# Attention and routed experts on one core: logits on column tiles, maxima in another bank, the bias on GpSimd, and a rewritten stretch between attention and experts

**Trace summary.** The page is one execution under the profiler, slowest core; times in us unless marked ns, Lnnn a source line. Parts: engine busy times, 40 slices in busy tenths (PEclk is TensorE's granted clock), DMA queues, the critical chain, the costliest instruction groups (busy, mean ns, idle before and its releaser), DMA issues.

```text
span 612.2 us, 21949 instructions
## 1 busy us (share of the span) xinstructions
PE 531.8 (87%) x8237; PEld 442.1 (72%) x8238; DVE 432.9 (71%) x1254; ACT 307.3 (50%) x672; POOL 346.1 (57%) x777
## 2 busy tenths in 40 slices
PE   3769999999999999999999999996009899899882
PEld 1347778888888888888888888775009788888882
DVE  3579666777888888787676767767617677777771
ACT  1425455555555556656555555343007666666661
POOL 7642544456567576576576666664503555565654
PEclk8669999999999999999999999999558999999997
DMA  6801340120120220220220210000121222222210
GB/s 177 222 2 35 99 131 26 32 63 25 54 69 11 69 67 13 67 60 19 67 58 19 64 50 20 20 20 15 55 56 40 64 70 66 66 70 70 62 54 13
DMA packets 53577, 34.60 MB, mean 57 GB/s; under 512 B 6034, under 2 KB 50910, under 8 KB 53488
## 3 DMA queue, kind: packets, MB, share of 16 engines
q1 hardware_dynamic: 47680, 24.65, 15.0%
q0 software_dynamic: 4352, 8.53, 4.2%
q10 hardware_dynamic: 1456, 0.19, 0.2%
HBM read 24.22 MB, written 9.65 MB: 55 GB/s over the span
## 4 chain that ended last, share of the span: by engine, by line
PE 55%; issue 19%; POOL 11%; DVE 8%; DMA 3%; SPq 2%; ACT 1%; POOLq 1%; ACTq 0%; DVEq 0%
PE PS L1080 13%; POOL out L459 8%; PE PS L1052 8%; PE PS L1035 7%; PE PS L1065 7%; PE PS L1022 5%; PE PS L1107 4%; PE PS L1124 2%; DMA ctxp<-in_ctx 2%; DVE nm L552 2%; DVE st L486 2%; PE PS L1016 1%; PE PS L1043 1%; PE PS L1119 1%; POOL carrier L449 1%
## 5 line engine op out<-in xcount | busy, mean ns | idle before, releaser
L878 ACT ACTIVATE shared<-PS 104x768 f32<-104x768 f32 x128 | 103.7, 810 | 88.1 <-PE PS L1065 88.0
L552 DVE TENSOR_REDUCE nm<-PS 128x8 f32<-128x616 f32 x128 | 102.3, 799 | 39.5 <-PE PS L1035 28.7
L1052 PE MATMUL PS<-xT,kbd 32*104 32x128 f32 x1536 | 117.9, 285 | 0.0
L1035 PE MATMUL PS<-kbd,xT 32*128 32x308 f32 x512 | 103.8, 482 | 0.0
L459 POOL DMA_INDIRECT out<-res,tin x72 | 75.0, 1042 | 30.2 <-issue 30.2
L1052 PEld LDWEIGHTS PS<-xT,kbd 32*104 32x104 f32 x1536 | 90.8, 167 | 0.1
L559 DVE RECIPROCAL rinv<-PS 128x128 f32<-128x128 f32 x64 | 61.3, 958 | 28.2 <-PE PS L1080 27.3
L393 POOL CAST nm<-nm 128x16 bf16<-128x16 f32 x64 | 13.3, 207 | 120.2 <-DVE nm L552 115.2
L422 POOL DMA_INDIRECT rows<-X,pos_i x64 | 66.7, 1042 | 16.7 <-issue 8.3
L1065 PEld LDWEIGHTS PS<-moving,pairsel 128*104 128x104 bf16 x768 | 56.3, 128 | 15.2 <-issue 12.5
L1065 PE MATMUL PS<-moving,pairsel 128*104 128x128 bf16 x768 | 66.9, 224 | 0.0
(11 more groups left out here) (206 smaller groups left out, 1088.9 us busy)
## 6 DMA issues: line engine op xcount, KB each, us to landing
ctxq<-in_ctx SPq DMA_DIRECT2D x32, 154.0 KB
tin<-rows SPq DMA_DIRECT2D x72, 66.0 KB, 1.9
X<-in_x SPq DMA_DIRECT2D x8, 512.0 KB, 6.9
ctxp<-in_ctx SPq DMA_DIRECT2D x16, 154.0 KB
ctxq<-in_ctx SPq DMA_DIRECT2D x16, 104.0 KB
ctxq<-in_ctx SPq DMA_DIRECT2D x16, 102.0 KB
out<-res,tin POOLq DMA_INDIRECT x72, 2.4
w2n<-in_ew SPq DMA_DIRECT2D x1, 1024.0 KB, 6.1
```

Source lines behind the costliest of these rows:

```text
L552: nc.vector.tensor_reduce(nm[:, b % 2, 2 * u * GH:2 * (u + 1) * GH].rearrange("p (g i) -> p g i", g=2), PS[:, 0:2, 0:GK].rearrange("p g (i ...
L878: nc.scalar.activation(PT[:, b % 2, 2 * u:2 * u + 2, :], PS[0:CR, 2 + 2 * u:4 + 2 * u, 0:CH * P], ACT.Exp, scale=float(1.0 / np.sqrt(HD))) ...
L1035: ins = nc.tensor.matmul(PS[:, v, 0:GK].rearrange("p (i k) -> p i k", k=SK), xT[r, q % 2, j * P:(j + 1) * P], kbd[r, q % 2, j, :, 0:SK], s ...
L1052: nc.tensor.matmul(PS[0:CR, 2 + g, c * P:(c + 1) * P], kbd[r, q % 2, j].rearrange("p i k -> p (i k)")[:, c * CR:(c + 1) * CR], xT[r, q % 2 ...
```

**Timings so far.**

| | before |
|---|---|
| time, median of 3 runs (lowest to highest) | 615.35 us (614.8 to 616.57) |
| profiled execution: its own time / span | 613.96 us / 612.2 us |
| TensorE, VectorE, ScalarE, GpSimd busy | 531.8, 432.9, 307.3, 346.1 us |
| 200 to 300 us (attention): TensorE, VectorE, GpSimd busy | 100.00, 80.70, 65.02 us of 100 |
| 425 to 435 us: TensorE, VectorE busy, granted clock | 3.36, 8.85 us of 10, 0.76 |
| 435 to 445 us: TensorE, VectorE busy, granted clock | 0.00, 4.22 us of 10, 0.50 |
| 445 to 455 us: TensorE, VectorE busy, granted clock | 0.00, 0.17 us of 10, 0.50 |
| 455 to 465 us: TensorE busy, granted clock | 6.96 us of 10, 0.53 |
| 465 to 475 us: TensorE busy, granted clock | 10.00 us of 10, 1.00 |

**Reference program.**

```python
# x (64, 128, 128), ctx (64, 77, 128); 16 heads of 8; 8 experts, D = 128, F = 256
x = x + tanh(g_x) * (attention(query=layernorm(x), key=ctx, value=ctx, mask) @ Wo.T + bo)
h = layernorm(x) * gamma + beta
shared = silu(h @ q(sw1).T) @ q(sw2).T            # q(): weights to -1, 0, 1 times a scale
probs = softmax(h @ router_w.T)                   # 8 experts
gate = one_hot(argmax(probs)) * max(probs)
routed = sum_e gate[e] * (silu(h @ q(ew1[e]).T) @ q(ew2[e]).T)
x = x + tanh(g_f) * (shared + routed)
```

**Change tried.** Four things are changed together.

- Logits: in the attention the router's weights, padded from 8 to 32 columns, are the stationary operand in four column tiles, and the four sequences' `hq` move through them at the same time. That gives logits by expert in bank 6; ScalarE copies them and TensorE transposes them into bank 7. The two last groups have the old orientation, with 32 columns.
- Maxima: the transposed maxima go into bank 2, one of the banks that the pairs' scores use next, instead of bank 6. They wait for the exponentials of the sequence before and no longer for the copies of bank 6.
- Bias: the bf16 matmul that added the output bias, and the splitting of the bias ahead of it, are gone; GpSimd adds the bias to X, once for each sequence, ahead of splitting the maxima.
- The stretch behind the attention: the pipeline ends two iterations earlier, and the last sequences, the last three groups and the weight transposes have a new order and other banks. The paddings' places are known before the tables are made; one padding is stored early, four go through SyncE's queue and four through ScalarE's. Five rows' stores move ahead of the last `root`. The last two experts' weights are copied after the tables, and TensorE gets 56 matmuls of 512 columns whose output nobody reads.

```diff
...
-RK = LG + 4 * 8
+RK = LG
...
+LAST_SUMS, LAST_PROJ, LAST_RANKS, LAST_LOGITS = 4, 5, 0, 1
+SP_PADS = 4
...
-        RWT = sb("RWT", [P, E])
+        RWT = sb("RWT", [P, GR])
+        lgT = sb("lgT", [P, P])
...
@@ -274,12 +277,13 @@
                     sp.dma_start(w2n[:, E], A["sw2"][:, :]).then_inc(ffw_in, 16)
             sp.wait_ge(lists_ready, 1)
-            sp.wait_ge(tables_ready, 1)
-            for e in range(NE):
+            sp.dma_start(A["rows"][E * REGION:E * REGION + P, :], padding[:]).then_inc(pads_out, 16)
+            sp.wait_ge(pads_known, 1)
+            for e in range(SP_PADS):
                 row = sp.value_load(pad_row_i[0:1, e:e + 1], min_val=0, max_val=E * REGION)
                 sp.dma_start(A["rows"][bass.ds(row, P), :], padding[:]).then_inc(pads_out, 16)
-
+            sp.wait_ge(tables_ready, 1)
             for k in range(PAYS):
                 sp.wait_ge(sorted_out[k], 16 * B // PAYS)
             sp.wait_ge(pads_out, 16 * NE)
...
+            def add_bias(b):
+
+                if b == 0:
+                    pool.wait_ge(bd_ready, 1)
+                pool.wait_ge(xn_ready, b // QB + 1)
+                nc.gpsimd.tensor_tensor(X[:, b, 0:D], X[:, b, 0:D], bo[:], ALU.add).then_inc(bias_added, 1)
+
...
                 if b < B:
+                    add_bias(b)
                     split_max(b)
                 if b == 0:
                     build_lists()
+            for b in range(B - 4 * QB + 1, B - 3 * QB + 2):
+                store_rows(b)
             root(NQ - 1, 0)
             root(NQ - 1, 1)
-            for b in range(B - 4 * QB + 3, B):
+            for b in range(B - 3 * QB + 2, B):
                 store_rows(b)
...
-            def split_bias():
-
-                step(nc.vector.tensor_copy(bo_part[:, 0], bo[:]))
...
-            split_bias()
+            step(nc.vector.tensor_copy(RWT[:, 0:E], PS[:, 4, 0:E]), rw_copied)
...
@@ -555,16 +557,18 @@
             def normalise(b):
+                bank = 7 if b < B - 1 else LAST_SUMS
                 dve.wait_ge(pv_done, b + 1)
-                nc.vector.reciprocal(rinv[:], PS[:, 7, P:2 * P]).then_inc(rinv_done, 1)
+                nc.vector.reciprocal(rinv[:], PS[:, bank, P:2 * P]).then_inc(rinv_done, 1)
                 dve.wait_ge(rinv_done, b + 1)
                 ge(dve, proj_done, b)
-                nc.vector.tensor_tensor(oT[:], PS[:, 7, 0:P], rinv[:], ALU.mult).then_inc(o_ready, 1)
+                nc.vector.tensor_tensor(oT[:], PS[:, bank, 0:P], rinv[:], ALU.mult).then_inc(o_ready, 1)
             def residual(b):
                 dve.wait_ge(proj_done, b + 1)
+                dve.wait_ge(bias_added, b + 1)
                 xb = X[:, b, 0:D]
-                nc.vector.tensor_tensor(xb, xb, PS[:, 7, 2 * P:3 * P], ALU.add).then_inc(x1_done, 1)
+                nc.vector.tensor_tensor(xb, xb, PS[:, 7 if b < B - 1 else LAST_PROJ, 2 * P:3 * P], ALU.add).then_inc(x1_done, 1)
                 dve.wait_ge(x1_done, b + 1)
...
@@ -694,22 +700,28 @@
                     normalise(t - 2)
+            read_ranks(NQ - 3, LAST_RANKS)
+            take_place(NQ - 3)
             finish_rows(NQ - 3)
-            for e in (0, 1, 2):
-                keep_wT(e)
-            for q, bank, copies in ((NQ - 2, 7, (3, 4)), (NQ - 1, 1, (7, 8))):
+            normalise(B - 1)
+            residual(B - 2)
+            aggregate(B - 2)
+            residual(B - 1)
+            aggregate(B - 1)
+            for q, between, behind in ((NQ - 2, (0,), (1, 2, 3, 4, 5)), (NQ - 1, (6,), ())):
                 dve.wait_ge(logits_done, q - (NQ - 3))
-                best_logit(q, bank)
+                best_logit(q, LAST_LOGITS)
                 mark_equals(q)
                 choose(q)
-                for e in copies:
+                for e in between:
                     keep_wT(e)
-                read_ranks(q, 0 if q == NQ - 2 else 7)
+                read_ranks(q, LAST_RANKS)
+                if q == NQ - 1:
+                    nc.vector.tensor_copy(pad_row_i[:, 0:E], free_row[:, 0]).then_inc(pads_known, 1)
                 take_place(q)
                 finish_rows(q)
-                if q == NQ - 2:
-                    for e in (5, 6):
-                        keep_wT(e)
+                for e in behind:
+                    keep_wT(e)
...
-            step(nc.vector.tensor_copy(pad_row_i[:, 0:E], free_row[:, 0]), tables_ready)
+            step(nc.vector.tensor_scalar(tile_row[:], tile_f[:], float(E * REGION), None, ALU.min), tables_ready)
+
+            for e in (7, 8):
+                keep_wT(e)
...
+            def copy_lgT(q):
+                act.wait_ge(lgT_psum, q + 1)
+                nc.scalar.copy(lgT[:], PS[:, 6, 0:P]).then_inc(lgT_copied, 1)
...
                 ge(act, shifted, 2 * b)
-                nc.scalar.copy(moving[0:PARTS * H, :], PS[0:PARTS * H, 6, 0:P]).then_inc(moving_ready, 1)
+                nc.scalar.copy(moving[0:PARTS * H, :], PS[0:PARTS * H, 2, 0:P]).then_inc(moving_ready, 1)
...
-            for t in range(B + 3):
+            for t in range(B + 1):
                 q, j = t // QB, t % QB
-                if 2 <= t < B + 2:
+                if j == 0 and q >= 3:
+                    copy_lgT(q - 3)
+                if t >= 2:
...
                     scale_w2(t - QUANT - 2 * NE - 2)
+            make_h(NQ - 2, 0)
+            make_h(NQ - 2, 1)
+            exps(B - 1, 0)
+            exp_logits(NQ - 3)
             copy_h(NQ - 2)
             exp_logits(NQ - 2)
             make_h(NQ - 1, 0)
             make_h(NQ - 1, 1)
             copy_h(NQ - 1)
             exp_logits(NQ - 1)
+            act.wait_ge(pads_known, 1)
+            for e in range(SP_PADS, E):
+                row = act.value_load(pad_row_i[0:1, e:e + 1], min_val=0, max_val=E * REGION)
+                act.dma_start(A["rows"][bass.ds(row, P), :], padding[:]).then_inc(pads_out, 16)
             def copy_tileT(g, k):
...
                 pe.wait_ge(nm_split, b + 1)
-                misc_free(b)
-                nc.tensor.matmul(PS[0:PARTS * H, 6, 0:P], nm3[:], identb[:], start=True, stop=True).then_inc(nmT_psum, 1)
+                ge(pe, exp_done, 2 * b)
+                nc.tensor.matmul(PS[0:PARTS * H, 2, 0:P], nm3[:], identb[:], start=True, stop=True).then_inc(nmT_psum, 1)
...
+                bank = 7 if b < B - 1 else LAST_SUMS
                 pe.wait_ge(exp_done, 2 * b + 2)
-                ge(pe, o_ready, b)
-                ge(pe, x1_done, b)
+                if b < B - 1:
+                    ge(pe, o_ready, b)
+                    ge(pe, x1_done, b)
...
@@ -1100,14 +1128,13 @@
             def project(b, logits_of=None, ranks_of=None):
+                bank = 7 if b < B - 1 else LAST_PROJ
                 pe.wait_ge(o_ready, b + 1)
-                ge(pe, x1_done, b)
-                if b == 0:
-                    pe.wait_ge(bo_ready, 1)
-                nc.tensor.matmul(PS[:, 7, 2 * P:2 * P + D], oT[:], WVO[:], start=True, stop=False)
-                ins = nc.tensor.matmul(PS[:, 7, 2 * P:2 * P + D], onesb[:], bo3[:], start=False, stop=True)
+                if b < B - 1:
+                    ge(pe, x1_done, b)
+                ins = nc.tensor.matmul(PS[:, bank, 2 * P:2 * P + D], oT[:], WVO[:], start=True, stop=True)
                 if logits_of is not None:
-                    ins = logits()
+                    ins = logits(logits_of)
                 if ranks_of is not None:
                     rank_rows(ranks_of, 7).then_inc(ranks_psum, 1)
                 ins.then_inc(proj_done, 1)
@@ -1119,11 +1146,24 @@
                     ins = nc.tensor.transpose(PS[:, 6, j * P:(j + 1) * P], hx[:, j, :], ident[:])
                 ins.then_inc(hT_psum, 1)
-            def logits(bank=7):
+            def logits_by_expert(q):
+
+                pe.wait_ge(hT_copied, q + 1)
                 for j in range(QB):
-                    ins = nc.tensor.matmul(PS[:, bank, LG + j * E:LG + (j + 1) * E],
-                                           hq[:, j * P:(j + 1) * P], RWT[:], start=True, stop=True)
+                    ins = nc.tensor.matmul(PS[j * GR:(j + 1) * GR, 6, 0:P], RWT[:], hq[:, j * P:(j + 1) * P],
+                                           start=True, stop=True, tile_position=(0, j * GR))
+                ins.then_inc(lgT_psum, 1)
+
+            def last_logits(bank):
+                for j in range(QB):
+                    ins = nc.tensor.matmul(PS[:, bank, LG + j * GR:LG + (j + 1) * GR], hq[:, j * P:(j + 1) * P], RWT[:],
+                                           start=True, stop=True)
                 return ins
+
+            def logits(q, bank=7):
+
+                pe.wait_ge(lgT_copied, q + 1)
+                return nc.tensor.transpose(PS[:, bank, LG:LG + P], lgT[:], ident[:])
             def misc_free(b):
                 q, j = b // QB, b % QB
@@ -1134,12 +1174,13 @@
                 if j == 2 and q + 2 < NQ:
                     pe.wait_ge(ctxT_copied, q + 3)
                 if j == 3 and q >= 2:
```

(70 more changed lines are left out.)

**Effect.** Faster: a run takes 4.8% less time than it did.

| | before | changed |
|---|---|---|
| time, median of 4 runs (lowest to highest) | 615.57 us (614.8 to 616.57) | 586.16 us (584.99 to 587.51) |
| profiled execution, time / span | 613.96 / 612.2 us | 585.59 / 583.8 us |

The ratio is 0.9522 (95% interval 0.9496 to 0.9549): 29.4 us less. The forecast was 591 us, with a range of 584 to 599.

What follows compares the result with a forecast made beforehand. TensorE's gapless queue bounds the attention, a serial chain from last logits to first tiles the end. Attention 9 + paddings 12 + last sequence's bank 1 + clock 2 = 24 us less, so 591 us, range 584 to 599.

Steps and rivals of the forecast that it cites:

- The paddings: Behind the attention: with places known before the tables and two queues, tiles start about when the tables are done; 12 us.
- The logits: Attention: eight passes on four column tiles plus one transpose save some 0.4 us in each of 14 groups, 6 us.
- The bank of the maxima: Attention: moving the transposed maxima to another bank removes a wait that cost nothing; no gain counted.
- The bias: Attention: each bias matmul starts 0.06 us ahead of the next matmul, so 64 of them are worth about 4 us.
- GpSimd's addition: Attention: about 0.4 us ahead of the maxima's split; on the chain in every sequence, 26 us and more, near 618 us.
- Behind the attention, without the paddings: End of the attention: the last sequence no longer waits for its bank; 1 us.
- The clock: Expert stage: first tiles ran at a granted clock of 0.53 for 10 us; full clock may give back 2 us.

**Why the prediction was right, and where it was not.**

The kernel went from 615.57 to 586.16 us. Two causes of nearly equal size give most of it. The first tiles of the expert stage no longer wait for nine paddings behind the tables: from the start of the last table to the first load the trace shows 12.80 us before and 0.97 us after, and putting the paddings back alone cost 12.3 us (598.48 us). And the attention, where TensorE has no gap, became 11.81 us shorter because three things left TensorE's queue: the old logits (6.0 us with them put back alone, from sequence 10 to 62), a wait for a bank of PSUM (3.3 us), and the bias (1.5 us).

- **The paddings (forecast 12 us, 11.8 in the traces).** Right. The nine issues held one queue for 9.14 us, and the loads had to wait for the last to land. With early places but only one queue the kernel took 590.83 us. Counted from the last logits its first tile came 2.2 us later than with two queues and 8.7 us earlier than with the paddings behind the tables, so the early places are the larger part. GpSimd's last row store ended at 422.5 us, ahead of the tables as forecast. The page "DMA: Bandwidth & Descriptors" of the Trainium skill (section "Anatomy of one DMA — SWDGE (gpsimd) path") puts most of a DMA's fixed cost of about 2.0 us into the confirmation that the last byte has landed, for DMAs of GpSimd's path; by that rule splitting queues saves issue time and no landing. The traces agree for SyncE's queue: 2.0 to 2.1 us between the end of the issuing of the paddings and the first load, with nine and with eight paddings in it.

- **The logits (forecast 0.4 us per group and 6 us in 14 groups; measured 0.56 per group, and 6.0 us in 13).** The mechanism was right, the price of a group too low. The forecast took eight passes in column tiles as a third of the 24 weighing passes, 0.29 us at most, and a transpose at 0.15 us. They held the queue 0.22 and 0.10 us, against 0.87 us for the eight passes before. With the old logits alone put back the kernel took 593.27 us, and the attention took 6.0 us more from sequence 10 to sequence 62. That is 0.46 us for each of 13 groups, since TensorE with its shorter queue waits for VectorE in some iterations. So the sum of 6 us was close because two misses offset each other.

- **The bank of the maxima (forecast: it removes a wait that cost nothing).** This step failed. With only the maxima put back into bank 6 the kernel took 590.87 us, and the attention 3.3 us more from sequence 10 to 62, 0.38 us in a group of four. Before, the work behind the projection wrote bank 6 as well and had to wait until ScalarE had copied the maxima out. That wait ended 0.59 us after the transpose of the maxima, and the projection and the bias matmul filled it almost exactly: TensorE looked busy without a gap, so the forecast read no wait.

- **The bias (forecast 0.06 us each, 4 us in 64 sequences).** The price of one matmul was right, but only together with the bank, and the sum was too high. With the bias alone put back the kernel took 592.18 us, of which 1.5 us lie between sequence 10 and 62 of the attention. An undisturbed iteration took 0.06 us more, which would be 3.2 us in these 52; the next point says where the rest went. The 0.06 us are a matmul of 128 columns at 2.4 GHz; the page "TensorE: Matmul & The Clock Gate" of the Trainium skill (section "Wait — 56ns, not 53.3ns?") states about 56 ns from start to start, and the traces agree with 0.05 to 0.07. But with the maxima in bank 6 the iterations that also transpose x took 5.64 us with the bias matmul and 5.64 without it. Taking off the bias alone would have bought almost nothing in these and in those that transpose `hx`, half of the iterations; that kernel was not run, it is read from the one with the bank put back.

- **GpSimd's addition (held 1 us back from the sum, and named as the strongest way to a slower kernel).** It took 0.47 us, more than the 0.4 estimated, and it does stand ahead of the split of the maxima. On that path the chain had room: in the iteration in which a row store stands ahead of it, the split ended at 238.46 us and TensorE took its result at 239.03. GpSimd waited for VectorE's maxima 23.1 us of 100 before and 13.0 after, so most of the addition came out of idle time. The cost came on a path that the forecast did not name. In eight of the 16 groups the addition began 0.06 to 0.16 us before VectorE's product of `eq` and `rank`, and that product took 0.37 to 0.47 us and ended 0.05 to 0.07 us after the addition; with the bias on TensorE it took 0.19 us all 16 times. Four times from sequence 10 to 62 TensorE then waited for VectorE's `oT` (the normalised output that the projection takes), 1.18 us in all, where with the bias on TensorE it never waited; ahead of each wait one operation of VectorE beside the addition was 0.21 to 0.34 us longer than in the kernel with the bias on TensorE. The undisturbed 3.2 us less the measured 1.5 put the whole price of the addition at about 1.7 us, an estimate. With the old logits alone put back the addition was still there and the iterations of sequences 28, 32, 36 and 40 took 5.49 to 5.50 us instead of 5.62 to 5.77, so the price also needs the shorter queue of TensorE.

- **Behind the attention, without the paddings (forecast 1 us, measured 2.7).** The last sequence in banks of its own and the new order gave 2.2 us up to the last logits and 0.5 us up to the tables. No run splits them.

- **The clock (forecast 2 us, 2.1 in the traces, not settled to the microsecond).** Without the filler matmuls the kernel took 590.9 us, and the granted clock was 0.50 from 420 to 435 us instead of 1.00, 1.00 and 0.81. From the first pair of tiles to the fifth the kernels whose granted clock at the first pair was 0.50 took 14.0 to 14.8 us. The five with fillers right ahead of the first pair, and a clock of 0.85 to 1.00 in its first 4 us, took 11.3, 12.4, 13.3, 13.5 and 14.9 us, by how far the clock fell afterwards; leaving out the fillers alone cost 1.6 us there. The whole stage, however, varied between 132.6 and 137.0 us for the same code, so the 2.1 us of its two traces is no measure of the clock by itself.

So 591 us came out close because the largest term was read from one row that held the path alone, and because in the attention a bias priced too high stood against a bank priced at nothing; that part was luck. The traces have 28.4 us where the sum had 24: 2.8 us more in the attention (11.81 against 9) and 1.7 us more behind it. The single reversals agree with that in the attention: 1.5 us for the bias, 3.3 for the bank and 6.0 for the logits from sequence 10 to 62 make 10.8, where the whole change gave 11.2 us. For the whole kernel the five reversals of single parts, each by its ratio to the kernel before (13.1, 6.5, 5.2, 8.4 and 4.8 us), add up to more than the gain, 38 us against 29.4; each has an interval of about 3 us, and all are set against one measurement of the changed kernel made apart from theirs, so a common offset of one or two microseconds in them can't be excluded.

**What to carry to other kernels.**

A queue without a gap may still contain a wait: here the copy that released the transposes ended 0.05 to 0.06 us before they started, the matmul in front of them was free, and taking it away buys nothing until the wait goes too. So price a removal by what the next instruction waits for, and change both together. Work moved to an idle engine can still slow another: look at what runs on VectorE while GpSimd does it, not only at the chain behind GpSimd. Short DMAs whose addresses are known early belong ahead of the last table, and spread over queues that are idle; what they cost is issue time in one queue (here about 1.0 us each) plus one landing (2.0 to 2.1 us).

**What the runs showed of the hardware.**

- Eight passes of 128 float32 columns on four column tiles with 128 rows of contraction held TensorE's queue for 0.22 us; eight passes of 8 columns, each with a new 128x128 float32 stationary operand, held it for 0.87 us. With 32 moving columns instead of 8 in the old orientation they held it for 0.81 us: the number of columns is not what they pay for.
- A tensor_tensor of VectorE (128x32 float32) that started 0.06 to 0.16 us after a 128x128 float32 addition of GpSimd took 0.37 to 0.47 us instead of 0.19, eight times, and ended 0.05 to 0.07 us after the addition each time. The one that started 0.05 us before the addition took 0.19 us. A tensor_scalar of 128x9 that started 0.01 us after such an addition took 0.51 us instead of 0.17.
- The fillers held TensorE's clock at 1.00 up to 432 us, but the stage's own start did not: the fillers ended at 430.4 us, TensorE had gaps until 434 us, and from 434 to 436 us the granted clock was 0.50, although TensorE was busy all that time; from 438 us it was 1.00 again. In the kernel with the old logits TensorE was busy for the same 2.09 us of the first 4 us from the first pair on, and the clock stayed at 1.00; what decides between the two no run shows.
